# Attention in a graph network: paired transposes for logits and values, maxima stored to DRAM

**Profiler page.** The page is one execution under the profiler, slowest core; times in us unless marked ns, Lnnn a source line. Parts: engine busy times, 40 slices in busy tenths (PEclk is TensorE's granted clock), DMA queues, the critical chain, the costliest instruction groups (busy, mean ns, idle before and its releaser), DMA issues.

```text
span 15961.4 us, 281228 instructions
## 1 busy us (share of the span) xinstructions
PE 11958.7 (75%) x54826; PEld 6795.5 (43%) x54826; DVE 10483.5 (66%) x32727; ACT 3017.1 (19%) x4249; POOL 11439.6 (72%) x11204
## 2 busy tenths in 40 slices
PE   5654444457776776888888887776666668999998
PEld 3332333333333333444544453333222226777776
DVE  5655555556665666777667756665555556888888
ACT  0000000010001000333233323332222221222222
POOL 5777777767775776577677767775777774777775
PEclk9999999998877887899899978886555557999999
DMA  7811111146654664677677756663111114566664
GB/s 295 359 18 15 15 15 15 15 112 196 192 170 149 191 199 141 198 234 237 194 232 234 235 169 197 197 197 100 33 33 33 33 33 118 152 152 152 152 153 121
DMA packets 1508305, 2269.61 MB, mean 142 GB/s; under 512 B 728651, under 2 KB 932811, under 8 KB 1488940
## 3 DMA queue, kind: packets, MB, share of 16 engines
q1 hardware_dynamic: 1065744, 1740.76, 33.9%
q0 software_dynamic: 417280, 476.00, 14.6%
q10 hardware_dynamic: 24348, 42.84, 0.8%
HBM read 1926.62 MB, written 331.85 MB: 141 GB/s over the span
## 4 chain that ended last, share of the span: by engine, by line
PE 48%; DVE 16%; issue 13%; DMA 12%; POOL 6%; DVEq 4%; ACT 1%; POOLq 1%; SPq 0%; ACTq 0%
PE psum L1662 11%; PE psum L1645 10%; DMA a_d<-wide 8%; DVE wide L1239 7%; POOL ring L655 6%; PE psum L1832 4%; PE psum L1728 3%; PE psum L1731 3%; DMA ring<-table,idx 3%; PE psum L1858 3%; PE psum L1847 3%; DVE ring L1149 2%; DVE agg L1163 2%; DVEq L1166 2%; PE psum L1605 2%
## 5 line engine op out<-in xcount | busy, mean ns | idle before, releaser
L655 POOL DMA_INDIRECT ring<-table,idx x10592 | 10507.2, 992 | 3836.1 <-issue 2894.2
L1645 PE MATMUL psum<-ring 128*64 128x128 f32 (+1 forms) x17856 | 4371.9, 353 | 3161.4 <-issue 1089.2
L1163 DVE TENSOR_TENSOR agg<-psum,agg 64x128 f32 (+1 forms) x10592 | 3003.1, 284 | 3762.9 <-PE psum L1645 3371.1
L1645 PEld LDWEIGHTS psum<-ring 128*64 128x64 f32 (+1 forms) x17856 | 2492.9, 184 | 5544.2 <-issue 3605.9
L1662 PE MATMUL psum<-xn_flat,stage 128*64 128x512 f32 (+3 forms) x8820 | 3186.9, 646 | 8.9 <-DMA xn_flat<-a_d 5.6
L1149 DVE TENSOR_SCALAR ring<-iota,dst_l,weight 128x128 f32<-128x128 f32 x7264 | 2535.1, 350 | 746.6 <-issue 515.5
L1662 PEld LDWEIGHTS psum<-xn_flat,stage 128*64 128x64 f32 (+1 forms) x8820 | 1182.1, 182 | 962.0 <-issue 866.8
L1239 DVE RECIPROCAL wide<-wide 128x512 f32<-128x512 f32 x416 | 1389.9, 3341 | 0.6
L729 ACT COPY idx<-src_i 128x16 int32 (+1 forms) x558 | 112.8, 202 | 6571.8 <-PE psum L1645 6501.6
L1735 PE MATMUL psum<-hist_hi,stage 128*128 128x98 bf16 x3344 | 804.0, 246 | 351.2 <-DVE hist_hi L1288 331.2
L680 POOL DMA_INDIRECT a_d<-wide x544 | 880.5, 1619 | 171.4 <-issue 167.7
(11 more groups left out here) (249 smaller groups left out, 11799.8 us busy)
## 6 DMA issues: line engine op xcount, KB each, us to landing
xn_flat<-a_d SPq DMA_DIRECT2D x1960, 512.0 KB
a_d<-wide SPq DMA_DIRECT2D x9, 25088.0 KB, 175.8
ring<-table,idx POOLq DMA_INDIRECT x10592
wide<-in_dst_rows SPq DMA_DIRECT2D x208, 512.0 KB
stage<-table SPq DMA_DIRECT2D x490, 128.0 KB
wide<-w_table SPq DMA_DIRECT2D x1664, 32.0 KB
wide<-edge_d SPq DMA_DIRECT2D x208, 256.0 KB
wide<-mask_d SPq DMA_DIRECT2D x416, 128.0 KB
```

Source lines behind the costliest of these rows:

```text
L655: pool.indirect_dma_start(gathered[:, k, 0:PASS_WIDTH[q]], None, table, bass.IndirectOffsetOnAxis(ap=idx[:, x, k:k + 1], axis=0))\
L1163: dve.tensor_tensor(to, (window3[k % 2] if q == 7 else window[k % 4])[0:w], to, ALU.add).then_inc(added, 1)
L1645: pe.matmul(window[k % 4][0:w], gathered[:, k, 0:w], onehot[:, k % ONEHOTS, :], start=True, stop=True)\
```

**Starting point.**

- median of 3 runs: 15984.12 us (15968.91 to 15988.83)
- profiled execution: time, span: 15963.3 us, 15961.4 us
- granted TensorE clock, mean: 0.862
- busy PE, DVE, ACT, POOL: 75%, 66%, 19%, 72% of the span
- chain that ended last: PE 48%, DVE 16%, issue 13%, DMA 12%, POOL 6%
- attention loop: from about 13,350 to 15,880 us of the span

**Task.**

```python
w1 = features @ W1
w2 = features @ W2
w3 = features @ W3
logits = w1[target] - w2[source] + d          # d: a small MLP of the edge's coordinates
seg_max = jax.ops.segment_max(logits, target, num_segments=m)
e = jnp.exp(logits - seg_max[target])
denom = jax.ops.segment_sum(e, target, num_segments=m)
a = e / denom[target]
out = jax.ops.segment_sum(a * (w3[source] + d), target, num_segments=m)
```

**Patch.** Per group, four transposes (`is_transpose`), each over two chunks at once, accumulate the gathered part into the logits, and four more into the values. For that the table's columns are interleaved (`l3_w[:, 0:128:2]` and `1:128:2`), and the stationary operand is read with a stride of two elements. The logits' transposes run last of the group's logits, after the edge term and the spread products. The maxima are no longer transposed, copied and multiplied with `star_sel`: ScalarE issues a DMA of them to `m_d`, and the border's column is counted ahead (`star_at`) and loaded once after the loop. The weights of stages 0, 1, 2, 6 and the `w1` product are read 128 columns wide with zero or unused columns, and `h_in` of stages 1 and 2 is made by VectorE instead of ScalarE.

```diff
+        m_d = dram("m_d", [P, HALF])
...
-                (l3_w[:, 0:64], a["l3_w2"]), (l3_w[:, 64:128], a["l3_w3"]), (l3_w[:, 128:192], a["l3_w1"]),
+                (l3_in[:, 0:64], a["l3_w2"]), (l3_in[:, 64:128], a["l3_w3"]), (l3_w[:, 128:192], a["l3_w1"]),
...
+            sp.wait_ge(star_known, 1)
+
             def attention_loads(c, h):
...
+            for h in range(2):
+                sp.wait_ge(m_stored[h], 16 * TURNS)
+            sp.dma_start(star[:], m_d[D:P, bass.ds(at, 1)], allow_slow_non_contiguous=True).then_inc(star_loaded, 16)
...
                 elif source == "affine":
-                    if f < 3:
-                        act.activation(h_in[:, bass.ds(i * SC, SC)], cols, ACT.Identity, bias=bn[:, 5:6],
-                                       scale=bn[:, 4:5])
...
-                act.copy(os_rows[x][:, :, :, 0:64], o_back.rearrange("p (j s w) -> p j s w", j=4, s=2))\
-                    .then_inc(o_copied, 1)
-                act.copy(os_rows[x][:, :, :, 64:128], s_back.rearrange("p (j s w) -> p j s w", j=4, s=2))
-
-            def maxima_back(c, x):
-                act.wait_ge(m_turned, c + 1)
-                act.copy(m_rows[x], m_back.rearrange("p (j s w) -> p j s w", j=4, s=2)[:, :, 1, :])\
+                act.copy(os_rows[x][:, :, :, 0:64], o_back.rearrange("p (j s w) -> p j s w", j=4, s=2))
+                act.copy(os_rows[x][:, :, :, 64:128], s_back.rearrange("p (j s w) -> p j s w", j=4, s=2))\
                     .then_inc(rows_ready, 1)
...
-                    if not at_start(c):
-                        maxima_back(c - 1, 1 - h)
+                    act.dma_start(m_d[:, bass.ds(c * GCOLS, GCOLS)], mm[:, h, 1:GCOLS + 1]).then_inc(m_stored[h], 16)
...
+                        if source == "affine" and f < 3:
+                            if at_start(i):
+                                dve.wait_ge(bn_done, f)
+                            dve.tensor_scalar(h_in[:, bass.ds(i * SC, SC)], agg[0:wi, bass.ds(i * SC, SC)], bn[:, 4:5],
+                                              bn[:, 5:6], ALU.mult, ALU.add).then_inc(h_kept, 1)
...
-                    dve.wait_ge(m_turned, c - 1)
+                    dve.wait_ge(m_stored[h], 16 * t)
...
-                    last = pe.matmul(prod[h][:, b * wo:(b + 1) * wo], z, w, start=True, stop=True)
+                    last = pe.matmul(prod[h][:, b * wo:b * wo + w.shape[1]], z, w, start=True, stop=True)
                     if how == "attention":
-                        last = pe.matmul(prod_w1[h][:, b * 64:(b + 1) * 64], z, l3_w[:, 128:192], start=True, stop=True)
+                        last = pe.matmul(prod_w1[h][:, b * 64:b * 64 + 128], z, l3_w[:, 128:256], start=True, stop=True)
...
-                if s == 1:
-                    pe.matmul(star, m_rows[x][:, j, :], star_sel[:, bass.ds(c * 4 + j, 1)], start=False, stop=False)
...
+            rows = ring[:, 0:K * P]
+
+            def add_turned(to, h, j, at, stop):
+                pair = rows[:, (h * 4 + j) * 2 * P + at:(h * 4 + j + 1) * 2 * P:2]
+                return pe.matmul(to[:, j * P:(j + 1) * P], pair, ident[:], start=False, stop=stop, is_transpose=True,
+                                 skip_group_check=True)
+
+            def logits(c, t, h, between):
...
                 pe.matmul(logit[h], ident[:], dt_in[:, h, :], start=True, stop=False, skip_group_check=True)
-                for s in range(2):
-                    for j in range(4):
-                        k = 2 * j + s
-                        to = logit[h][s * D:(s + 1) * D, j * P:(j + 1) * P]
-                        pe.wait_ge(gathered_s[h * GROUP + k], 16 * (TURN0(7) + t + 1))
-                        pe.matmul(to, gathered[:, h * GROUP + k, 0:64], ident[:], start=False, stop=False,
-                                  skip_group_check=True)
-                        if j == 3:
-                            between()
-                if halfway:
-                    halfway()
+                between()
                 for s in range(2):
                     pe.wait_ge(spread_ready, 2 * c + s + 1)
                     for j in range(4):
                         k = 2 * j + s
                         to = logit[h][s * D:(s + 1) * D, j * P:(j + 1) * P]
-                        last = pe.matmul(to, w1_win[:, h * GROUP + k, :], spread[:, 4 * s + j, :], start=False,
-                                         stop=k == GROUP - 1, skip_group_check=True)
-                        if k == GROUP - 1:
-                            last.then_inc(logits_ready, 1)
-                        elif j == 3 or (s, j) == (0, 1):
+                        pe.matmul(to, w1_win[:, h * GROUP + k, :], spread[:, 4 * s + j, :], start=False, stop=False,
+                                  skip_group_check=True)
+                        if j % 2 == 1:
                             between()
+                for j in range(4):
+                    for s in range(2):
+                        pe.wait_ge(gathered_s[h * GROUP + 2 * j + s], 16 * (TURN0(7) + t + 1))
+                    settle(pe)
+                    last = add_turned(logit[h], h, j, 0, j == 3)
+                last.then_inc(logits_ready, 1)
...
-            def turn_maxima(c, h):
-
-                pe.wait_ge(o_copied, c + 1)
-                settle(pe)
-                for j in range(4):
-                    last = pe.transpose(m_back[:, j * P:(j + 1) * P], mm[:, h, 1 + j * P:1 + (j + 1) * P], ident[:])
-                last.then_inc(m_turned, 1)
...
-                for k in range(GROUP):
-                    j, s = k // 2, k % 2
-                    last = pe.matmul(value[s * D:(s + 1) * D, j * P:(j + 1) * P], gathered[:, h * GROUP + k, 64:128],
-                                     ident[:], start=False, stop=k == GROUP - 1, skip_group_check=True)
-                    if k == GROUP // 2 - 1:
+                for j in range(4):
+                    last = add_turned(value, h, j, 1, j == 3)
+                    if j == 1:
                         between()
                 last.then_inc(values_ready, 1)
```

More of the change, by code:

```diff
@@ L195, in build @@
         iota_p = sb("iota_p", [P, 1])
-        l0_w = sb("l0_w", [D, 3, D])
+        l0_w = sb("l0_w", [D, 4, D])
         l0_b = sb("l0_b", [D, 3])
@@ L202, in build @@
         l1_w2 = sb("l1_w2", [P, 128])
-        l1_w3 = sb("l1_w3", [P, 64])
+        l1_w3 = sb("l1_w3", [P, 128])
         l1_b = sb("l1_b", [P, 320])
-        l3_w = sb("l3_w", [D, 192])
+        l3_in = sb("l3_in", [D, 128])
+        l3_w = sb("l3_w", [D, 256])
         mlp = sb("mlp", [P, 2, 128])
@@ L209, in build @@
         centred = sb("centred", [P, 2])
+        star = sb("star", [D, 1])
+        star_at = sb("star_at", [1, 1], I32)
         small = sb("small", [P, 16])
@@ L264, in build @@
         os_rows = [x.rearrange("p (j s w) -> p j s w", j=4, s=2) for x in (sflat[:, 0:GROUP * P], part(GROUP * P))]
-        m_rows = [sflat[:, 1024 + 256 * x:1280 + 256 * x].rearrange("p (j w) -> p j w", j=4) for x in range(2)]
         assert at[0] <= NP, at[0]
@@ L302, in build @@
         prod = [flat[:, 1024 * h:1024 * h + SC] for h in range(2)]
-        prod_w1 = [psum[:, 4 + h, 0:SB * 64] for h in range(2)]
+        prod_w1 = [psum[:, 4 + h, :] for h in range(2)]
         back = flat[:, 2048:2048 + SC]
@@ L312, in build @@
         value = psum[:, 2, :]
-        o_back, s_back, m_back = psum[:, 3, :], psum[:, 4, :], psum[:, 3, :]
-        star = psum[0:D, 7, 0:1]
+        o_back, s_back = psum[:, 3, :], psum[:, 4, :]
+        star_count = psum[0:1, 7, 0:1]
         def dense(x, w):
@@ L333, in build @@
         consts = sem("consts")
+        spare_cleared = sem("spare_cleared")
         pool_own = sem("pool_own")
@@ L349, in build @@
         init_done = sem("init_done")
+        h_kept = sem("h_kept")
         zero_done = sem("zero_done")
@@ L397, in build @@
         turned_back = sem("turned_back")
-        o_copied = sem("o_copied")
-        m_turned = sem("m_turned")
+        m_stored = [sem("m_stored0"), sem("m_stored1")]
+        star_counted = sem("star_counted")
+        star_known = sem("star_known")
+        star_loaded = sem("star_loaded")
         rows_ready = sem("rows_ready")
@@ L436, in _ @@
             small_loads = [
-                (l0_w[:], a["l0_w"].rearrange("l i o -> i l o")),
+                (l0_w[:, 0:3], a["l0_w"].rearrange("l i o -> i l o")),
                 (l0_b[:], a["l0_b"]), (l0_gamma[:], a["l0_gamma"]), (l0_beta[:], a["l0_beta"]),
                 (l0_prelu[:], a["l0_prelu"].partition_broadcast(D)),
-                (l1_w1[:], a["l1_w1"]), (l1_w2[:], a["l1_w2"]), (l1_w3[:], a["l1_w3"]),
+                (l1_w1[:], a["l1_w1"]), (l1_w2[:], a["l1_w2"]), (l1_w3[:, 0:64], a["l1_w3"]),
                 (l1_b[:], a["l1_b"].partition_broadcast(P)),
-                (l3_w[:, 0:64], a["l3_w2"]), (l3_w[:, 64:128], a["l3_w3"]), (l3_w[:, 128:192], a["l3_w1"]),
+                (l3_in[:, 0:64], a["l3_w2"]), (l3_in[:, 64:128], a["l3_w3"]), (l3_w[:, 128:192], a["l3_w1"]),
```

(45 more changed lines are left out.)

**Outcome.** New time over old: 0.9961, so close to no change.

The changed kernel takes 15927.78 us (median of 6 runs, 15905.82 to 15939.52) against 15986.48 us before (6 runs): a ratio of 0.9961, 95% interval 0.9949 to 0.9974. That is 59 us faster; about 135 were forecast. The profiled execution has a span of 15904.0 us, against 15961.4 us before.

A forecast was written before the change was run, and what follows sets the result against it. With TensorE relieved, GpSimd's gathers, partly stretched beside VectorE, were to bound the attention loop at 11.4 us per group instead of 12.05: 208 x 0.65 us = 135 us saved, perhaps 5 us net cost elsewhere; predicted 15,850 us, range 15,725 to 15,990.

The forecast's parts named there:

- about 135 were forecast: Attention loop of 208 groups: a group falls from 12.05 to 11.4 us, 208 x 0.65 us = 135 us saved.
- slack: Attention loop: part of GpSimd's 2 us stretch per group only locks it to VectorE's rhythm; about 1.4 us is kept.
- TensorE would need about 9 us per group and stop being the limit: Attention loop: TensorE loses 5.1 us per group, gains two transpose sets of 0.66 us each; 3 us net taken from 12.05.
- VectorE allows no less than 10.4 us per group: Attention loop: VectorE's unchanged work is a floor, so at most 1.5 us per group, 310 us in all, can be gained.
- GpSimd would be the next limit: Attention loop: gathers and gaps fill 12.07 us per group; at 0.94 us per gather they would take 10.0 us.
- Of GpSimd's 2 us of waits per group, 1.4 would stay: Attention loop: stretch beside VectorE's wide operations shrinks to about 1.4 us, so a group takes 11.4 us.
- The rest would cost 5 us net: Border column load, maxima read back and wider node-stage matmuls, less ScalarE's saving from giving h_in to VectorE: perhaps 5 us.
- The other side: Rival: GpSimd holds 12.05 us, maxima stores delay gathers, wider node matmuls cost 50 us: about 16,035 us; slower by over 0.2%: 0.11.

**Why the prediction was too large: GpSimd's waits were not slack.**

The main cause of the small gain: once TensorE had less to do, GpSimd's gathers held the attention loop, and they kept almost all of their waits beside VectorE. TensorE's busy time fell by 178 us per 1000 us, but a group of eight chunks fell only from 12.03 to 11.85 us, because eight gathers of 1.179 us with gaps of 0.31 us fill it. With one gather of eight left out, the kernel before stayed at its time (ratio 1.000) and the changed one fell by 170 us. With the factors moved to PSUM, which are one operand of VectorE's sum scan and of its weighted scan, a gather fell to 0.988 us and the changed kernel by 312 us.

Point by point:

- TensorE would need about 9 us per group and stop being the limit: right, at 9.7 us busy. With one gather of eight left out the loop before still took 12.03 us per group, so TensorE set it; after the change it waits 104 us per 1000 us ahead of the transposes.
- VectorE allows no less than 10.4 us per group, at most 1.5 us or 310 us in all: the 10.4 us are about right, the difference is not. From 12.05 to 10.4 us are 1.65 us, over 208 groups some 340 us. With the factors of the two scans in PSUM, which took most of GpSimd's waits away, a group came to 10.35 us, with VectorE busy 972 of 1000 us, and the loop to 345 us less than before.
- GpSimd would be the next limit, through waits beside VectorE's wide operations: right, and the kind of operation is now known. Gathers that start beside an operation with two operands in SBUF took 1.1 to 1.9 us in the mean, and 0.94 to 0.96 us beside one with a PSUM operand. With those factors moved to PSUM, and nothing else, the mean gather fell from 1.179 to 0.988 us and the time by 312 us.
- Of GpSimd's 2 us of waits per group, 1.4 would stay: this step failed. Measured, 8 x (1.179 - 0.94) = 1.9 us stayed. The forecast took part of the waits for slack that would vanish once GpSimd became the limit, an estimate with no row behind it. But a gather waits for whatever operation with two SBUF operands runs when it starts, and with TensorE relieved the gathers met others: their waits fell from 80 to 20 us per 1000 us in the sum scan and rose from 31 to 75 us in the weighted scan and from 12 to 33 us in VectorE's two comparisons of `dst`. So the loop gave 43 us instead of 135, and 30 us in another execution of the same loop. Why the moved waits add up to nearly the old sum was not tried.
- The rest would cost 5 us net, with the wider matmuls on the cost side: the sign was wrong. In one stage, with weights read 128 columns wide, the granted clock from 9,450 to 9,500 us was 0.83 instead of 0.50, and 23 us were saved; with that stage 64 wide again, 20 of those came back. So some 20 of the 59 us gained came from a term that the forecast had as a cost. Against that, the loop's first scan comes 10.9 us later behind the tables than before (38.7 instead of 27.8 us); how much of that is the wait for the border column was not tried apart.
- The other side, with the 256 KB of maxima per group delaying the gathers: did not happen. With the store cut to 2 KB the gather stayed at 1.179 us.

The Trainium skill's page "SBUF — State Buffer" ("Who interferes with whom") states that a VectorE instruction with two SBUF inputs contends with a GpSimd instruction that reads SBUF; these traces agree with it, at 0.94 us without such an instruction and up to 1.9 us in the mean with one.

**What to carry to other kernels.**

Before one engine is relieved, add up the busy time and the gaps of the next one in the same stage: here GpSimd's gathers and gaps already filled the 12 us of a group. Taking work from TensorE gave the loop some 30 to 43 us; taking most of GpSimd's waits away after that gave 303 us more. A wait should be counted as slack only if the trace shows what takes its place; here the gathers met other operations of two SBUF operands. Before such an operation is changed, count the gathers that start in it: 43 of 675 in the ends comparisons gave nothing, 170 in the two scans gave nearly all. Where GpSimd's gathers run beside VectorE, try an operand in a free PSUM bank: it cost VectorE nothing here (1274 against 1272 ns per scan).

**What the runs showed of the hardware that was not expected.**

- A gather that starts beside a VectorE operation with two SBUF operands ends a fixed time after it: 0.75 us after a scan, 0.82 us after an elementwise operation. If a second such operation follows without a gap, the gather waits for both, up to 2.11 us. With one operand of the two scans in PSUM the 191 gathers that started in them took 0.952 us at most.
- With one gather of eight left out, a group's waits beyond 0.94 us came to 1.1 us in the kernel before, which TensorE held, and to 2.1 us in the changed one, which the gathers hold. VectorE was busy 862 and 911 of 1000 us. What sets the sum of the waits was not tried.
- TensorE was busy about alike at 9,450 to 9,500 us in two kernels, 42.28 and 43.01 of 50 us, and was granted 0.83 of its clock with 128-column reads and 0.50 with 64-column ones. 0.50 is the lower of the two levels, 1.2 GHz; from 9,480 to 9,500 us the changed kernel shows 1.00, the upper one.
